# Attention in runs of four scores and four sums, with other orders and banks

**Profile.** How to read it: one execution, slowest core, us unless ns; L and a number is a source line. 1 busy time by engine, 2 the same in 40 slices (tenths; PEclk the granted TensorE clock), 3 DMA queues, 4 the chain that set the end, 5 groups by cost and what they waited for, 6 DMA issues and landing times.

```text
span 269.9 us, 6019 instructions; the slowest of 8 cores (265.8 to 269.9 us)
## 1 busy us (share of the span) xinstructions
PE 252.8 (94%) x2292; PEld 198.2 (73%) x2292; DVE 172.4 (64%) x508; ACT 137.0 (51%) x303; POOL 43.6 (16%) x110
## 2 busy tenths in 40 slices
PE   7999699999999999999979999799999999999892
PEld 7988578778897778886758888567656666677781
DVE  0542588835577665898565899646997899832233
ACT  2375223885223664223775005647577687677530
POOL 5000400005200007000105263104111111110100
PEclk9999999999999999999999999999999999999998
DMA  4998703079790204950001990044670000000001
GB/s 73 299 218 221 165 1 78 3 182 209 187 165 7 81 0 117 155 80 0 2 0 44 224 165 7 8 114 119 120 117 4 2 2 2 2 4 4 2 0 39
DMA packets 15820, 21.76 MB, mean 81 GB/s; under 512 B 3056, under 2 KB 14064, under 8 KB 15408
## 3 DMA queue, kind: packets, MB, share of 16 engines
q1 hardware_dynamic: 15792, 21.38, 37.4%
HBM read 15.48 MB, written 3.80 MB: 71 GB/s over the span
## 4 chain that ended last, share of the span: by engine, by line
PE 70%; DVE 9%; SPq 8%; ACT 5%; issue 4%; DMA 3%; DVEq 0%; ACTq 0%
PE ps L1196 24%; PE ps L1270 18%; PE ps L1387 7%; PE ps L1371 6%; PE ps L1338 6%; DMA mask<-in_need_row 3%; SPq L625 2%; PE ps L1328 2%; PE ps L1367 2%; PE ps L1347 1%; PE ps L1188 1%; DVE ps L1000 1%; ACT relu L833 1%; SPq L600 1%; PE ps L1394 1%
## 5 line engine op out<-in xcount | busy, mean ns | idle before, releaser
L1270 PE MATMUL ps<-wd,hT 128*128 128x256 f32 x256 | 58.4, 381 | 2.2 <-ACT hT L780 2.2
L1270 PEld LDWEIGHTS ps<-wd,hT 128*128 128x128 f32 x256 | 47.8, 190 | 8.9 <-ACT hT L780 2.8
L1196 PE MATMUL ps<-xT,wall 128*128 128x512 f32 x192 | 51.9, 415 | 0.7 <-DVE mxp L1000 0.6
L1000 DVE CUSTOM_DVE_ANT_0 ps<-ps,mask 128x512 f32<-128x512 f32 x64 | 43.3, 702 | 2.9 <-PE ps L1338 2.7
L1196 PEld LDWEIGHTS ps<-xT,wall 128*128 128x128 f32 x192 | 35.9, 189 | 8.6 <-DVE mxp L1000 0.9
L905 ACT ACTIVATE pr<-ps 128x512 f32<-128x512 f32 (+3 forms) x64 | 28.1, 496 | 12.0 <-PE ps L1371 12.0
L1371 PE MATMUL ps<-Q,K 128*128 128x128 bf16 (+6 forms) x384 | 26.3, 206 | 0.0
L1196 PE MATMUL ps<-wall,xT 128*128 128x264 f32 (+1 forms) x132 | 24.7, 325 | 0.8 <-ACT moe L843 0.6
L833 ACT ACTIVATE relu<-ps 128x512 f32<-128x512 f32 x32 | 19.1, 597 | 11.8 <-PE ps L1196 11.3
L1104 DVE TENSOR_REDUCE mxp<-ps 128x1 f32<-128x512 f32 x32 | 21.0, 686 | 4.4 <-PE ps L1338 4.3
L1371 PEld LDWEIGHTS ps<-Q,K 128*128 128x128 bf16 x384 | 21.4, 98 | 3.0 <-issue 1.1
(11 more groups left out here) (125 smaller groups left out, 369.9 us busy)
## 6 DMA issues: line engine op xcount, KB each, us to landing
k_parts_d<-parts SPq DMA_DIRECT2D x8, 384.0 KB, 3.9
K<-k_parts_d SPq DMA_DIRECT2D x4, 768.0 KB, 12.0
raw_x<-in_xT SPq DMA_DIRECT2D x8, 256.0 KB, 7.9
K<-ones SPq DMA_DIRECT2D x4, 512.0 KB, 6.1
K<-k_parts_d SPq DMA_DIRECT2D x4, 512.0 KB, 6.1
raw_u<-in_up_w SPq DMA_DIRECT2D x4, 256.0 KB, 7.7
wd<-in_down_w SPq DMA_DIRECT2D x1, 1024.0 KB, 11.5
x<-in_x SPq DMA_DIRECT2D x2, 512.0 KB, 8.6
```

The lines of the kernel that those rows point to most:

```text
L1000: return nc.vector.tensor_tensor_reduce(scores, scores, mask[:, first:first + w], 1.0, LOWEST, ALU.add, ALU.max, dst)
L1196: mm = nc.tensor.matmul(dst, lhs(a, k), rhs(b, k), start=(n == 0), stop=(n == 3 * len(chunks) - 1))
L1270: mm = nc.tensor.matmul(ps[:, bank_of(ring), 0:D], hid[:, i, P * j:P * j + P], wd[:, i, :], start=(i == 0), stop=(i == IC - 1))
```

**Old kernel.**

- median of 3 runs: 272.84 us (271.11 to 273.04)
- the profiled execution's own time: 271.68 us
- its span, slowest core: 269.9 us
- PE busy: 252.8 us (94%)
- PE weight loads busy: 198.2 us (73%)
- DVE busy: 172.4 us (64%)
- ACT busy: 137.0 us (51%)
- POOL busy: 43.6 us (16%)

**Computes.**

```python
x = x + 0.5 * ffn(layernorm(x))
x = x + attention(layernorm(x))        # causal, 16 heads of width 16, S = 2048, D = 256
x = x + 0.5 * ffn(layernorm(x))
# ffn(h): residual y = square(relu(h @ up_w)) @ down_w + (h @ expert_w) * (sum of the top two of h @ gate_w)
#         then a layernorm of y with gamma and beta; hidden width 1024
# attention: softmax(Q K^T / 4 + causal mask) V, then @ Wo.T
```

**Modification.** Scores and sums come in runs of four; the sums of a run follow the scores of the next. Pieces, values and other work are put one by one between the scores of a run, from run 5 on three pieces in even runs and four in odd ones. Eight places for exponentials replace six. All sums use bank 1. The last values and the last turn of rows take banks 2 and 3 in the pieces' ring, instead of 4 to 7 and 3. Turns of normalized rows come one place earlier, the maxima's turns after other counts, and the order in the tail is changed.

```diff
--- before.py
+++ after.py
@@ -42,23 +42,20 @@
 YW = D + E
 PARTS = 6 * DH
 NSH = 3
-NPR = 6
+NPR = 8
 EPS = 1e-5
 QU = 4
 UW = I // QU
 LOWEST = -3.0e38
 SCALE = float(DH) ** -0.5
 KB = 1024
-TURN_AFTER = 3
-TURN_LATE = 9
-FACTOR_AFTER = 4
+TURN_AFTER = 5
+TURN_LATE = 4
+FACTOR_AFTER = 2
 TURN_B = 5
 PHASES = 3
 LATE = PHASES - 1
-RUN = 2
-LAG = 4
-LATE_TURN_BANK = 3
-SUM_BANKS = (1, 2, 3, 1)
+RUN = 4
 
 
 
@@ -124,8 +121,6 @@
                         later.append((pieces + FACTOR_AFTER, "factor", f, g))
                     later.append((pieces + (TURN_AFTER if early else TURN_LATE), "mturn", f, g))
                     later.sort()
-        if LATE in phases:
-            steps += [("zero", bank) for bank in SUM_BANKS[1:3]]
         while later:
 
             steps.append(("pause", f))
@@ -195,8 +190,9 @@
                 normal_rows("b", c - 1)
             if last and i == TURN_B:
                 add(("preexp",))
-            if c and i in (TURN_B, TURN_B + 1):
-                add(("turn", "b", c - 1, i - TURN_B))
+            for h in range(2):
+                if c and i == TURN_B + h - (c > 1) - (c == 1) * h:
+                    add(("turn", "b", c - 1, h))
             if c == 1 and i in (1, 3, 4):
                 add(("split_qkv", 1 + (i > 1) + (i > 3)))
             if c == 0 and i % 2 == 0 and i < 2 * QU - 2:
@@ -213,75 +209,67 @@
             if j:
                 add(("norm", v - 1))
             if last:
-                add(("stats", "b", c, j - 1) if j else ("zero", 1))
+                add(("stats", "b", c, j - 1) if j else ("zero",))
             if c >= 2:
                 feed(early, 1, "max0")
             add(("down0", v))
             if not last and j in (1, 2):
                 add(("xsplit", c + 1, j - 1))
+            if c >= 2:
+                feed(early, 1, "max0")
             add(("down", v))
             add(("root2", v))
-            if c >= 2:
-                feed(early, 1, "max0")
         if not last:
             add(("norm", v))
 
     steps = [(f, g, first_key(f) + n) for f in range(PHASES) for g in range(NG) for n in range(TILES)]
-    done = 0
-
-    def sums(i):
-
-        add(("pv", i))
-        f, g, kt = steps[i]
-        at = kt - first_key(f)
-        if at == TILES - 1:
-            add(("acc", f, g))
-
-    def between(i):
-
-        f, g, kt = steps[i]
-        at = kt - first_key(f)
-        if at == 1 and NG * f + g:
-            add(("accT", f - (g == 0), (g - 1) % NG))
-        elif (f, g, at) == (1, 0, 3):
-            add(("attT", 0))
-        elif (f, g, at) == (1, 0, 5):
-            add(("proj", 0))
-        elif (f, g, at) == (1, 1, 3):
-            add(("turn", "a", NC, 0))
-            statistics("a", NC)
-
-    def pair(*what):
-
-        nonlocal done
-        for e in range(done, min(done + RUN, len(steps))):
-            add(("s", e))
+    end, runs, halves = NC - 1, len(steps) // RUN, TILES // RUN
+
+    def put(what):
+
         for e in what:
             if isinstance(e, int):
                 feed(late, e, "max1")
             elif e[0] == "early":
-                feed(early, len(early), "max0")
+                feed(early, e[1], "max0")
+            elif e[:2] == ("stats", "a"):
+                statistics("a", e[2])
             else:
                 add(e)
-        if done >= LAG:
-            for e in range(done - LAG, done - LAG + RUN):
-                sums(e)
-            between(done - LAG + RUN - 1)
-        done += RUN
-
-    end = NC - 1
-    pair(("v", end - 1, 0), ("norm", NT - 1), ("stats", "b", end, TC - 1), ("mean", "b", end))
-    pair(("v", end - 1, 1), ("root", "b", end), 2)
-    pair(("v", end - 1, 2), ("early",))
-    pair(("v", end - 1, 3), ("rows", "b", end))
-    pair(("turn", "b", end, 0), 1)
-    pair(("turn", "b", end, 1), 1)
-    pair(("k", end, 0), 1)
-    pair(("k", end, 1), 1, ("k2", end, 0), ("k2", end, 1), ("stack", end))
-    for j in range(0, TC, 2):
-        pair(("v", end, j), 1, ("v", end, j + 1), 1)
-    while done < len(steps) + LAG:
-        pair(2)
+
+    def sums_of(n):
+
+        for e in range(RUN * n, RUN * n + RUN):
+            add(("pv", e))
+        if n % halves == halves - 1:
+            f, g, kt = steps[RUN * n]
+            add(("acc", f, g))
+
+    def run(n, *between):
+
+        for k in range(RUN):
+            put(between[k])
+            add(("s", RUN * n + k))
+        put(between[RUN])
+        if n:
+            sums_of(n - 1)
+
+    run(0, (), (("v", end - 1, 0),), (("norm", NT - 1), ("stats", "b", end, TC - 1), ("mean", "b", end)), (("v", end - 1, 1),),
+        (("early", 1), ("root", "b", end), 2))
+    run(1, (1,), (("v", end - 1, 2),), (("early", len(early)),), (("v", end - 1, 3),), (("rows", "b", end),))
+    run(2, (1,), (("turn", "b", end, 0),), (1,), (("turn", "b", end, 1),), ())
+    run(3, (1,), (("k", end, 0),), (("k", end, 1),), (1,), (("accT", 0, 0), ("k2", end, 0), ("k2", end, 1), ("stack", end), 1))
+    run(4, (("v", end, 0),), (1,), (("v", end, 1), 1), (("v", end, 2),), (1, ("v", end, 3)))
+    here = {(10, 0): ("accT", 0, NG - 1), (10, 3): ("attT", 0), (11, 1): ("proj", 0), (12, 1): ("turn", "a", NC, 0), (12, 4): ("stats", "a", NC)}
+    for n in range(5, runs):
+        between = [(), (1,), (1,), (1,), (1,) if n % 2 else ()]
+        f, g, kt = steps[RUN * (n - 3)]
+        if n % halves and (f, g) != (0, NG - 1):
+            between[3] += (("accT", f, g),)
+        for k in range(RUN + 1):
+            between[k] += (here[n, k],) if (n, k) in here else ()
+        run(n, *between)
+    sums_of(runs - 1)
     assert not late
     first, second = NC, NC + 1
     add(("preroot",))
@@ -290,17 +278,17 @@
     add(("hid", 0, 1))
     add(("attT", OT - 1))
     add(("hturn", 0, 0))
+    add(("hturn", 0, 1))
     add(("proj", OT - 1))
-    add(("hturn", 0, 1))
+    add(("moe", NT))
     add(("turn", "a", second, 0))
-    add(("moe", NT))
+    add(("down0", NT))
     statistics("a", second)
     add(("hid", 1, 0))
     add(("hid", 1, 1))
-    add(("down0", NT))
+    add(("down", NT))
     add(("hturn", 1, 0))
     add(("hturn", 1, 1))
-    add(("down", NT))
     add(("root2", NT))
     add(("moe", NT + 1))
     add(("norm", NT))
@@ -327,7 +315,7 @@
 def psum_banks():
 
     rings = {"up": (2, 3), "k": (2, 3), "max0": (2, 3), "max1": (2, 3), "down": (4, 5), "v": (4, 5), "moe": (6, 7), "max0m": (6, 7)}
-    used = {2: 0, 4: 0, 6: 0, 8: 0}
+    used = {2: 0, 4: 0, 6: 0}
     own = {"hid": 2, "hturn": 4, "moe": 6, "down": 7}
     banks = {}
     for e in ORDER:
@@ -335,15 +323,21 @@
             banks[e] = (own[e[0]] + e[2],)
         elif e[0] in ("moe", "down") and e[1] >= NT:
             banks[e] = (own[e[0]],)
-        elif e[0] == "s" or e[0] == "v" and e[1] >= NC - 2:
-            banks[e] = (4 + used[8] % 4,)
-            used[8] += 1
+        elif e[0] == "s":
+            banks[e] = (4 + e[1] % RUN,)
+        elif e[0] == "v" and e[1] >= NC - 2:
+            banks[e] = (rings["k"][used[2] % 2],)
+            used[2] += 1
         elif e[0] in rings:
             ring = rings[e[0]]
             banks[e] = (ring[used[ring[0]] % 2],)
             used[ring[0]] += 1
         elif e[0] == "turn":
-            banks[e] = (LATE_TURN_BANK,) if e[1:] == ("b", NC - 1, 1) else (e[3],)
+            if e[1:] == ("b", NC - 1, 1):
+                banks[e] = (rings["k"][used[2] % 2],)
+                used[2] += 1
+            else:
+                banks[e] = (e[3],)
         elif e[0] in ("q", "mturn", "accT", "attT", "proj"):
             banks[e] = (0,)
     return banks
@@ -541,9 +535,6 @@
         def split_part(n, k):
 
             return wu[k][:, :, n * UW:(n + 1) * UW] if n < QU else wg[k]
-
-        def sum_bank(f, g):
-            return SUM_BANKS[g] if f == LATE else 1
 
         MEAN_BANKS = (0, 1, 4, 5, 6)
         SPLIT_FFN = QU + 1
@@ -899,7 +890,7 @@
                         act.wait_ge(hid_done, IC * NC)
                     if e == 4:
 
-                        act.wait_ge(xs_lo, KC * (NC - 1))
+                        act.wait_ge(xs_lo, KC * NC)
                     if e >= NPR:
                         act.wait_ge(pv_done, e - NPR + 1)
                     nc.scalar.activation(weights_of(e)[:, :, q0:P], ps[:, bank_of(event), :].rearrange("p (j q) -> p j q", j=G)[:, :, q0:P],
@@ -909,7 +900,7 @@
                     act.wait_ge(pv_done, GROUP_END[(t, g)])
                     if t:
                         act.wait_ge(acc_turned, NG * (t - 1) + g + 1)
-                    nc.scalar.copy(sums[:, g], ps[:, sum_bank(t, g), g * P:(g + 1) * P]).then_inc(acc_out, 1)
+                    nc.scalar.copy(sums[:, g], ps[:, 1, g * P:(g + 1) * P]).then_inc(acc_out, 1)
                 elif kind == "factor":
                     g = what[0]
                     act.wait_ge(below_ready, 2 * (g + 1))
@@ -1116,14 +1107,9 @@
                     nc.vector.tensor_copy(Q[PARTS:SCORE, 0, G * g:G * g + G, :],
```

(23 more changed lines are left out.)

**Outcome.** Slower: a run takes 1.7% more time than it did.

The changed kernel took 276.46 us (median of 4 runs, 275.9 to 277.54) against 272.59 us for the kernel before: a ratio of 1.0174, 95% interval 1.0137 to 1.0211. The median of the eight core spans in the profiled execution rose from 269.45 to 272.0 us. Over more executions it rose further, from 267.65 us (21 of the kernel before) to 272.5 us (four of the changed one). All ratios, and these medians of cores, compare fast executions alone, while a median in microseconds stands over all executions of its kernel; the profile of the kernel with only its turns of rows earlier is of a slow one, 1.9% above its fastest, so its front is not compared.

What follows compares the result with a forecast made beforehand. What TensorE issues was taken to set the end, with VectorE close behind. Switches -4.8, bursts +3, elsewhere -2 and tail -0.7 sum to -4.5 us of 272.8: 268.3 us, range 264.5 to 272.5.

Steps and rivals of the forecast that it cites:

- The switches, -4.8 us: From first scores to last sums, 24 changes between scores and sums instead of 48, about 0.2 us each: minus 4.8 us.
- the bursts, +3 us: At the third and fourth piece in a row TensorE waits 0.3 us each on VectorE's banks: net plus 3 us.
- Elsewhere, -2 us: At turned rows and the last chunk's sums, earlier turns, the moved bank and later sums give back 2 us.
- the tail, -0.7 us: In the tail, moe and down0 cover gaps of 0.17 and 0.24 us and shorter VectorE hops: minus 0.7 us.
- The named way to a slower kernel: Bursts wait on VectorE at full price, 0.6 to 0.9 us per run of pieces, values too: 275 us; slower had 0.11.

**Why the prediction was wrong.**

**The direction was wrong.** Forecast were 268.3 us (264.5 to 272.5) and a 62% chance of a gain of over 1%; measured were 276.46 us. The failed step is the forecast sum: it had no term for what the change does to the opening of the attention, from the first scores to the ninth step, where the last rows are still being normalized. The opening took 16.2 us against 6.8 before. That 9.4 us is more than all gains together. It is the main cause: with three edits of the order that bring the opening to 8.3 us, and the runs of four, the bursts of pieces (the products of 512 keys for the separate pass of maxima), the shared banks and the tail kept, the kernel took 1.0022 (0.9986 to 1.0058) of the kernel before instead of 1.0174.

**What filled the opening.** GpSimd computes two unrelated things in the one list's order: the root that ends the last row tile's normalization, and the parts of the subtracted maxima. The change turned the early maxima after five pieces instead of three, and moved a piece ahead of the down products. GpSimd then stood 4.78 us for TensorE to turn the maxima of the group of heads before, with the root behind it; VectorE stood 3.12 us for the root; TensorE stood 4.62 us for VectorE. Putting the root ahead of these parts on GpSimd alone cut TensorE's wait to 1.97 us and the opening to 12.9 us. Turning after three pieces, alone, cut the opening to 10.65 us. The two order changes put into the kernel before, with its runs of two and its own banks, made it 3.5% slower (281.86 us), with VectorE standing 5.44 us for the root. The last 2.3 us, to 8.3, came from letting VectorE read the down products of the last row tile ahead of a maximum, and from one piece less in a row.

**The clock made it dearer.** On the profiled core of the changed kernel TensorE was busy for 0.88 us of the five from 165 us, and its granted clock behind that was 0.50, the 1.2 GHz level (columns: stretch, its length, busy us of TensorE, its loads, VectorE, ScalarE and GpSimd, then clock, DMA share, GB/s):

```profile
165.00:170.00 5.00, 0.88 (x10) 0.36 (x7) 2.08 (x8) 0.76 (x3) 2.39 (x9) 0.83 0.00 0
170.00:175.00 5.00, 4.34 (x31) 3.73 (x32) 3.01 (x6) 1.35 (x4) 0.60 (x1) 0.50 0.01 3
```

With the root put ahead on GpSimd alone, core 0 kept 1.00 through the opening and needed 11.7 us; core 1 fell to 0.66 from 170 to 175 us and needed 13.1. With the maxima turned after three pieces, six cores kept it and needed 10.65 us, and two fell to 0.66 and 0.70 and needed 11.9. So a fallen clock costs some 1.2 to 1.4 us there (values between the two levels are means over the stretch). The Trainium skill, page "TensorE: Matmul & The Clock Gate", Part 1, says that the gate has a half and a full rate, and that the rate follows how busy TensorE has been of late; by that rule the trace agrees, with 0.50 behind a stretch of 0.88 us of work in five. The forecast had no term for it.

**The switches, -4.8 us, and the bursts, +3 us.** Forecast was that 24 fewer changes between scores and sums save 0.2 us each and that bursts of pieces give 3 us back, -1.8 us net. Measured from the ninth step to the last sums: 75.0 against 75.1 us, so nothing. The saving is visible. Four sums at full width now take 1.00 us (224.92 to 225.92), where two took 0.57:

```profile
224.92 1.07 PE L1373 MATMUL ps<-pr_far,V 128*17 128x128 f32 x32
225.92 0.40 PE L1357 MATMUL ps<-Q,K 128*128 128x128 bf16 x4
...
234.09 0.39 PE L1324 MATMUL ps<-K,Q 96*128 96x512 bf16 x1 [0.36 <-DVE mxp L991]
...
246.21 0.30 PE L1380 MATMUL ps<-ident,sums 128*128 128x128 f32 x1 [0.61 <-ACT Q L915]
```

The other rows show where it went: waits on maxima at the fourth piece, and, in the last groups, on the late maxima's parts (0.43 us) and their copy (0.61 us), which the forecast didn't count. The stage as a whole, on a core of the kernel before, of the changed kernel, and of the changed kernel with each late maximum taken over half of its keys (stretch, length, TensorE's busy us, clock, DMA share, GB/s):

```profile
171.00:246.17 75.17, 72.32 (x1306) 1.00 0.22 44
```

```profile
175.67:250.67 75.00, 69.66 (x1300) 1.00 0.21 44
```

```profile
172.97:244.01 71.04, 67.67 (x1300) 1.00 0.21 47
```

TensorE has 2.7 us less to do in the changed kernel and stands idle for 2.5 us more. With VectorE's late maxima halved the stage fell to 72.0 us at the median. So the switches' gain is real, but waits took all of it: the term of +3 for the bursts was too small for what VectorE takes back. How far the -4.8 was also too large isn't separated, as the kernel before wasn't run with halved maxima. The Trainium skill, page "TensorEngine Tiling (Array Packing)", says that changing the tiling mode drains TensorE; sums write blocks of 17 rows and scores all 128, and the 0.14 us that the trace shows per change (twice 0.57 against 1.00 us) agrees.

**Elsewhere, -2 us, and the tail, -0.7 us.** The forecast gave earlier turns of the normalized rows, a moved bank and later sums 2 us, from TensorE's waits of 1.3 and 1.5 us for turned rows and 0.4 and 0.3 us for a copy. Only the first of these lies in the front. It is gone, and the least front is 3.0 us shorter (146.0 against 149.0), but not for that alone: the late turn of the maxima also took away a wait of 0.7 us for VectorE's copy of a row of maxima, which the forecast didn't name (a wait of 0.9 us for a maximum came up beside it). The other waits lie between the ninth step and the last sums. They fell to 0.3 and 0.2 us, and the stage is as long as before, so they brought no time. The tail fell from 23.7 to 22.5 us, more than forecast; TensorE's waits there, 0.7 us in all, are gone.

**The named way to a slower kernel** was bursts at full price and values (the products that make V) waiting in the pieces' banks, 275 us. It holds a small part: 1.12 us of the opening is the first values waiting for a maximum in a shared bank. But the larger part hung on the late turn and on GpSimd's order, which the forecast never looked at; GpSimd was busy for only 16% of the span.

**What stays open.** The three edits that mend the opening took 7.9 us off it, but the ratio fell by only 0.0152, about 4.1 us. Some 0.9 us is a longer least front and 0.6 us a longer later stage. The longer front has a cause in the traces: without the late turn, TensorE waits 1.1 us in it for VectorE's copy of a row of maxima, and on two of eight cores the granted clock fell behind that wait, to 0.69 and 0.70. Their spans are 268.0 and 267.6 us, where the five cores with neither this fall nor an early wait have 264.3 to 265.4. In the ten executions of that kernel 44 of 80 cores have a mean clock of 0.994 or less, with spans of 268.5 us on average against 266.7 for the others; of the kernel before it is 3 of 88. So the late turn bought time in the front that mending it gives back. That this makes up all of the remaining 2.3 us is not shown: the two intervals leave more than 1 us open, and without a trace it can't be said where the clock fell in the other nine executions. Nor was it tried which of the last two edits of the opening gave its 2.3 us.

**What to carry to other kernels.**

When one list orders all engines, follow a moved item through every engine's own line, the idle ones first: an engine busy 16% of the span can still hold the chain when an item with a late wait is put ahead of one that others need. Where two phases overlap (here the last normalization and the first scores), count bank releases and engine lines item by item, and don't use the steady stage's price. And before counting on time freed on one engine, check that the next one can supply it: in the kernel before VectorE was already busy for 7.9 to 9.2 of every 10 us from 190 to 230 us, and so the fewer switches bought nothing.

**What the runs showed that was not expected.**

- A wait of 1.97 us at the same place left the granted clock at 1.00 on one core and was followed by 0.66 on another of the same run, which made openings of 11.7 and 13.1 us. In the front of the kernel with its opening mended, a wait of 1.08 us (behind one of 0.39 us) was followed by a fall on two of eight cores and by none on the other six.
- The front differs by 4 to 6 us between the cores of one run (149.0 to 152.7 us in the kernel before, 146.5 to 152.5 with the maxima turned after three pieces), while the opening of the kernel before is 6.8 us and its later stage 75.1 to 75.2 us on every core. Much of this comes from one load at the start. In seven of the eight profiles the slowest core is the one whose VectorE waited longest for the load of beta, 3.8 to 5.3 us, while others of the same profile hardly waited; TensorE then stood 2.0 to 3.6 us for its first down products.
- One profile can mislead on this. In the profile of the kernel with its opening mended the median core is 4 us ahead of that of the kernel before (265.4 against 269.45 us); over all executions compared they are level (267.75 against 267.65 us).
